# The start of a convolution block on eight cores: z of tile 0 ahead of the second half of b1, one filling matmul, four warm-ups, and pi's high part copied by ScalarE

**Trace summary.** One profiled execution on the slowest core, in us unless ns is written; L12 is line 12 of the kernel. 1 busy time (PEld: TensorE's weight loads), 2 busy tenths in 40 slices (PEclk: granted clock), 3 DMA queues, 4 the chain that ended last, 5 costly groups with the idle time before them and its releaser, 6 DMA issues.

```text
span 260.4 us, 3629 instructions; the slowest of 8 cores (258.1 to 260.4 us)
## 1 busy us (share of the span) xinstructions
PE 255.3 (98%) x1306; PEld 224.6 (86%) x1306; DVE 221.9 (85%) x341; ACT 176.3 (68%) x260; POOL 16.1 (6%) x21
## 2 busy tenths in 40 slices
PE   7989999999999999999999999999999999999995
PEld 5789999998888988888889888888898888888895
DVE  2467999999999999979799799797996999978332
ACT  4357998879649677597595785976857575656450
POOL 1000000002100100101001001010010010101000
PEclk9959999999999999999999999999999999999999
DMA  6999453221657363480762614106024042244421
GB/s 142 286 337 303 161 155 116 45 83 14 158 121 190 50 147 115 76 202 32 151 160 43 158 51 79 76 0 150 3 37 114 0 78 77 48 117 111 127 105 50
DMA packets 14520, 29.07 MB, mean 112 GB/s; under 512 B 1167, under 2 KB 12295, under 8 KB 14375
## 3 DMA queue, kind: packets, MB, share of 16 engines
q1 hardware_dynamic: 10960, 22.97, 29.5%
q0 software_dynamic: 3264, 5.74, 13.6%
q10 hardware_dynamic: 279, 0.14, 0.2%
HBM read 22.29 MB, written 6.55 MB: 111 GB/s over the span
## 4 chain that ended last, share of the span: by engine, by line
PE 98%; DVE 0%; issue 0%; POOL 0%; POOLq 0%
PE out_ps L330 40%; PE f_ps L330 28%; PE t_ps L330 13%; PE z_ps L350 10%; PE t_ps L473 2%; PE out_ps L438 2%; PE out_ps L465 1%; PE f_ps L455 1%; PE out_ps L415 1%; PE t_ps L446 1%; DVE x_sb L752 0%; DVE xres_sb L814 0%; POOL t_sb L901 0%; POOLq L966 0%
## 5 line engine op out<-in xcount | busy, mean ns | idle before, releaser
L789 DVE SCALAR_TENSOR_TENSOR acc_sb<-t_sb,vecs,acc_sb 128x480 f32<-128x480 f32 (+1 forms) x224 | 139.8, 691 | 1.4 <-ACT acc_sb L565 1.4
L591 ACT ACTIVATE g_sb<-f_ps,b 128x480 f32<-128x480 f32 (+1 forms) x56 | 35.7, 639 | 37.3 <-PE f_ps L330 37.2
L803 DVE TENSOR_TENSOR g_l<-g_sb,g_h 128x960 fp32r<-128x960 f32 (+1 forms) x28 | 31.1, 1110 | 18.2 <-ACT g_h L595 18.2
L330 PE MATMUL f_ps<-g_h,w_h 128*128 128x480 f32 (+1 forms) x112 | 42.3, 378 | 0.2 <-issue 0.2
L330 PE MATMUL f_ps<-g_h,w_l 128*128 128x480 f32 (+1 forms) x112 | 41.4, 370 | 0.0
L330 PE MATMUL out_ps<-g_l,w_h 128*128 128x480 f32 (+1 forms) x112 | 41.4, 369 | 0.0
L330 PE MATMUL out_ps<-g_h,w_l 128*128 128x480 f32 (+1 forms) x112 | 41.3, 369 | 0.0
L330 PE MATMUL f_ps<-g_l,w_h 128*128 128x480 f32 (+1 forms) x112 | 41.3, 369 | 0.0
L330 PE MATMUL out_ps<-g_h,w_h 128*128 128x480 f32 (+1 forms) x112 | 41.2, 368 | 0.0
L350 PEld LDWEIGHTS z_ps<-toep_sb,xw_sb 120*128 120x128 f32 (+1 forms) x224 | 28.8, 201 | 1.6 <-DMA xw_sb<-in_xw 0.9
L350 PE MATMUL z_ps<-toep_sb,xw_sb 120*128 120x120 f32 (+1 forms) x224 | 29.4, 286 | 0.7 <-DVE x_sb L752 0.7
(11 more groups left out here) (78 smaller groups left out, 354.2 us busy)
## 6 DMA issues: line engine op xcount, KB each, us to landing
xw_sb<-in_xw SPq DMA_DIRECT2D x12, 512.0 KB, 6.4
x_sb<-in_x SPq DMA_DIRECT2D x12, 480.0 KB, 7.3
out<-xres_sb SPq DMA_DIRECT2D x12, 480.0 KB, 3.1
xres_sb<-in_x POOLq DMA_DIRECT2D x11, 480.0 KB, 6.0
t_sb<-in_raw_w SPq DMA_DIRECT2D x1, 1024.0 KB, 12.5
xw_sb<-in_xw SPq DMA_DIRECT2D x2, 320.0 KB, 6.3
x_sb<-in_x SPq DMA_DIRECT2D x2, 320.0 KB, 7.1
g_sb<-in_raw_w SPq DMA_DIRECT2D x2, 256.0 KB, 3.9
```

Of the source, the lines that this page charges most:

```text
L330: ins = mm(dst, stat[i][a], mov[i][b], start=(first and i == 0 and p == 0), stop=(last and i == n - 1 and p == len(PASSES) - 1))
L591: activation(g2_sb[:, c, 0:npx(t)], f1_ps[c % 2][:, 0:npx(t)], ACT.Gelu, bias=b1[:, c:c + 1]).then_inc(gelu2_done, 1)
L789: stt(a, t1_rows(tiles, k, dh, dw), tap_w(dh, dw, k), a, ALU.mult, ALU.add) \
L803: tt(g2_l[:, two, 0:npx(t)], g2_sb[:, two, 0:npx(t)], g2_h[:, two, 0:npx(t)].bitcast(f32), ALU.subtract).then_inc(g2_l_done, 1)
```

**Old kernel.**

| what | value |
|---|---|
| time, median of 3 runs | 262.44 us (261.45 to 290.68) |
| time of the profiled execution | 262.17 us |
| its span, slowest core | 260.4 us (cores: 258.1 to 260.4) |
| TensorE busy (PE) | 255.3 us, 98% |
| VectorE busy (DVE) | 221.9 us, 85% |
| ScalarE busy (ACT) | 176.3 us, 68% |
| chain that ended last | PE 98% |
| DMA engines, 5 to 25 us, core 7 | mean busy share 0.92 to 1.05 |

**Computes.**

```python
h = batch_norm(x)
h = irfft2(rfft2(h) * (alpha_real + 1j * alpha_imag))     # 80 x 80, 256 channels
res2 = h
t = conv1x1(h, pi_w, pi_b)
y = gelu(dwconv3(t, dw_w, dw_b))
y = conv1x1(y, fpw_w, fpw_b)
y = gelu(conv1x1(y, ffn1_w, ffn1_b))
y = conv1x1(y, ffn2_w, ffn2_b)
h = conv1x1(y, po_w, po_b) + res2
out = conv1x1(h, post_w, post_b) + x
```

**Change tried.** TensorE does four warm-ups instead of five. z of tile 0 now comes ahead of the second half of b1's matmuls, and one more matmul on zeros (the same as a warm-up, of 256 columns, into a bank that nothing uses yet) comes between the two. The copy that makes pi's high part moves from VectorE to ScalarE, after w1's two copies and ahead of tile 0's affine. VectorE adds b1 after res2 and res_low of tile 0 instead of before them.

```diff
--- before.py
+++ after.py
@@ -34,7 +34,7 @@
 BANK = 512
 assert sum(TILE_ROWS) == H and ROWS == GROUPS * GROUP and NPX <= BANK
 assert all(r % GROUPS == 0 for r in TILE_ROWS)
-WARM_UP = 5
+WARM_UP, FILL = 4, 1
 FF_LAG, LAST_LAG = 4, 5
 
 UNITS = [(t,) for t in range(TILES)]
@@ -468,14 +468,18 @@
                 last.then_inc(w2_made, 1)
 
 
+            def keep_warm(n):
+                for _ in range(n):
+                    mm(t1_ps[0][:, 0:256], zeros[:, 0:128], zeros[:, 0:256], start=True, stop=True)
+
             pe.wait_ge(zeros_set, 1)
-            for _ in range(WARM_UP):
-                mm(t1_ps[0][:, 0:256], zeros[:, 0:128], zeros[:, 0:256], start=True, stop=True)
+            keep_warm(WARM_UP)
             make_w1(0)
             make_b1(0)
             make_w1(1)
+            z_stage(0)
+            keep_warm(FILL)
             make_b1(1)
-            z_stage(0)
             z_stage(1)
             t1_stage(0)
             z_stage(2, 0, 1)
@@ -609,6 +613,10 @@
                 act.wait_ge(w1_made, k + 1)
                 activation(w1_hl[0][:, k, :], out_ps2[:, k, :], ACT.Copy).then_inc(w1_copied, 1)
 
+            def copy_pi():
+                act.wait_ge(pi_loaded, 16)
+                activation(pi_hl[0][:, :, :], r_pi, ACT.Copy).then_inc(pi_split, 1)
+
             def copy_p():
                 act.wait_ge(p_made, 2)
                 activation(r_p[:, :, :].rearrange("p k n -> p (k n)"), p_ps, ACT.Copy).then_inc(p_copied, 1)
@@ -632,6 +640,7 @@
             bn_root()
             copy_w1(0)
             copy_w1(1)
+            copy_pi()
             affine(0)
             res_high(0)
             affine(1)
@@ -722,7 +731,6 @@
 
             def split_pi():
                 dve.wait_ge(pi_loaded, 16)
-                copy(pi_hl[0][:, :, :], r_pi[:, :, :]).then_inc(pi_split, 1)
                 dve.wait_ge(pi_split, 1)
                 tt(pi_hl[1][:, :, :], r_pi[:, :, :], pi_hl[0][:, :, :].bitcast(f32), ALU.subtract) \
                     .then_inc(pi_split, 1)
@@ -827,9 +835,9 @@
             split_w1(0)
             split_w1(1)
             split_pi()
-            take_b1()
             res2(0)
             res_low(0)
+            take_b1()
             res2(1)
             res_low(1)
             taps(0, 0, 8)
```

**Estimate beforehand.** TensorE, at 98% of the span, was taken to set the end. The slowest core's 260.4 - 2.3 + 0.4 = 258.5 us of span plus 1.8 us gave 260.3 us, set slightly higher at 260.6 us, range 259.2 to 262.6 us.

**After the run.** About level: a run takes 0.36% less time than it did.

The changed kernel takes 261.03 us, median of 18 executions, against 262.23 us for the kernel before, also of 18. The ratio is 0.9964 with a 95% interval of 0.9952 to 0.9977: faster by 0.36%, clear of the noise and far inside 2%.

The account below looks back on a forecast made before the run.

Parts of the forecast that it names:

- the gap costs the slowest core its clock: Before z of tile 1, TensorE's 0.74 us wait for res2 drops core 7's clock and costs it about 2.3 us.
- res2 of tile 0 comes about 0.5 us forward: On VectorE, moving the 0.42 us copy of pi and b1's two adds brings res2 forward by roughly 0.5 us.
- the gap shrinks to between nothing and 0.3 us: Before z of tile 1, the gap falls from 0.74 us to 0 to 0.3 us; every core keeps its clock.
- the earlier res2 hardly reaches the end: On core 3 tile 1's affine waits for x until 15.07 us, so the 0.5 us hardly reaches the end.
- The sum: Slowest core's span: 260.4 - 2.3 + 0.4 = 258.5 us, or 260.3 us of time with 1.8 us between span and time.
- the term of 0.4 us: In the slowest core's span, 0.4 us is added for cores whose loads land later.
- The forecast of 260.6 us: Whole kernel's time, a little above the sum because only two cores were read closely; range 259.2 to 262.6 us.
- The way to the other side: One warm-up less, TensorE runs dry waiting for weights or xw, gap exceeds 0.74 us, all cores lose clock: about 263.5 us.
- the feared 263.5 us: Kernel's time if the gap before z of tile 1 grows past 0.74 us and all cores fall to the lower clock.

**Why the prediction was right, and where its sizes were off.**

The main cause: in the kernel before, TensorE stood idle for 0.74 us ahead of z of tile 1 (its 16 matmuls for that tile, waiting for VectorE's res2 of tile 0), and in 28 of 32 executions at least one core had a long dip of its clock (0.988 or less over the span; in the profile 1.2 GHz from about 14 to past 20 us) and ended about 2 us later than the others (mean span 260.41 against 258.59 us). The time is that of the slowest core, so nearly every execution paid it. The change fills the gap, and such a core appeared in 2 of 17 executions. A short dip, below, is a mean clock of 0.989 to 0.995. With two filling matmuls in the gap alone, and no other part of the change, the kernel took 261.14 us against 262.28 us; with the change in place and a gap of about 0.57 us put back, by making TensorE wait for tile 0's res_low, it took 261.99 us.

- That the gap costs the slowest core its clock, about 2.3 us: right for that core. Core 7's affine of tile 1 started at 15.00 us and an undisturbed core ends 243.05 us after that, at 258.05 us; it ended at 260.4 us. The kernel could not gain as much: in the same execution core 2's affine started at 16.46 us, so with every clock kept core 2 would have set the end at an estimated 259.5 us. That TensorE, at 98% of the span, sets the end holds only from about 30 us on; before that the chain of a core that kept its clock runs through tile 1's x, ScalarE and VectorE.
- That res2 of tile 0 comes about 0.5 us forward: too small. It came from 13.51 to 12.41 us on core 7. The copy of pi and b1's two adds are 0.73 us of VectorE's time (0.42, 0.15 and 0.16 us), and the split of w1, which comes ahead of them on VectorE, began another 0.35 us earlier (10.38 in place of 10.73 us).
- That the gap shrinks to between nothing and 0.3 us, so that the clock stays up: nearly right. Six cores had none, two had 0.36 and 0.48 us. But the size of the gap is not the whole condition. With the filling matmul taken out of the changed kernel 20 of 40 cores had a dip, some of them with no gap at all; they were short, all but one, and the time was 261.24 us. With the matmul in place and tile 1's x loaded later, 32 of 80 had one. With the filling matmul, no core lost the clock in the profiled execution (all at 1.00), but "on every core" was too strong over many: 2 long and 10 short dips among 136.
- That the earlier res2 hardly reaches the end, since tile 1's affine waits for its x: right. Core 3, at the upper clock both times, went from 258.1 to 258.0 us. With that load moved behind another of 512 KB the time rose to 262.91 us, and on the six cores that kept the clock the span was again the affine's start plus 243.0 to 243.1 us.
- The sum, 260.4 - 2.3 + 0.4 = 258.5 us of span: the term of 0.4 us for cores whose loads land later was mis-sized. The slowest span was 259.0 us in the profiled execution and 259.2 us in the median over 17. From the 258.1 us of core 3, on which the sum rests, that is 1.1 us, because the slowest of eight landings of x counts: tile 1's affine started at 15.99 us on core 2 of the changed kernel, against 14.98 us on core 3. The forecast gain of 1.8 us was also taken from 262.44 us, the median of three, which over 18 executions was 262.23 us. Measured, the medians differ by 1.2 us. The forecast of 260.6 us had added 0.3 us to the sum's 260.3 us for cores not read; that came 0.4 us short of the measured 261.03 us.
- The way to the other side, a warm-up less that leaves TensorE dry and grows the gap: it did wait for weights, 0.20 us on core 7 ahead of w1's first half and 0.93 us on core 6 ahead of its second, but z of tile 1 had no gap behind it on either, and both kept the clock. A larger gap, 1.02 us, did come when TensorE's part of the change (four warm-ups, the new order, the filling matmul) was run without VectorE's and ScalarE's, through b1's adds and not through the loads, and the kernel then took 262.74 us. Three of eight cores kept the clock (0.999 or 1.000) even so, and the time stayed below the feared 263.5 us.

The parts are not additive. The part on VectorE and ScalarE alone (pi's copy on ScalarE, b1's adds after res_low) gave 260.94 us, the part on TensorE alone 262.74 us, and both 261.03 us. Filling the gap with matmuls on zeros or taking VectorE's work out of the way of res2 is each enough, and the second adds nothing to the time. Why the latter is enough is shown less well: most of its cores still waited 0.45 to 1.25 us, for the load of xw, yet 26 of its 27 dips were short. What the dropped warm-up does by itself was not tried.

**What to carry to other kernels.**

Where TensorE is busy for 98% of the span, compare the cores' granted clocks and spans before counting instructions: a gap under 1 us cost a core 2 us here and the kernel 1.2 us, and it showed in no busy share. Try to keep TensorE at work across each short wait, by useful work or by a matmul on zeros, and check that the reordered work is not itself what the awaited engine waits for. Once the clock is kept, look at the slowest core's first loads, since the time is the slowest of eight landings.

**What the runs showed of the hardware.**

- In the kernel before a TensorE gap of 0.74 us, with busy stretches on both sides, went with a fall to the lower clock on four of eight cores; cores 1, 3, 4 and 5 kept the clock with the same gap. The length of the gap does not decide it: with the gap put back into the changed kernel, three of the six cores with 0.56 or 0.57 us had a long dip and three none, and the two with 0.86 and 1.62 us had a short one. What decides it stays open.
- A dip needs no idle time: with VectorE's and ScalarE's part alone, two cores fell just after 14 us after more than 12 us without a break, the last of it one-column and narrow matmuls. Without the filling matmul 20 of 40 cores had a dip, with it 12 of 136, but with it and tile 1's x loaded later 32 of 80; what the matmul does for the clock is not settled by these.
- Dips came in two lengths: the short ones ended at 17 to 19 us, the long ones beyond 20 us. With a gap of 0.57 us put back 11 cores of 96 had the long one and 39 the short; with VectorE's and ScalarE's part alone 1 of 80 and 26. The long one moves the time most: 262.32 against 261.41 us for the executions of the kernel before with and without one (28 and 4). Short ones cost a core up to 1.1 us (core 6 of the kernel before, 259.7 us against 258.6 us), most of it hidden behind the slowest core. Why the one or the other comes was not settled.
- TensorE's idle time by itself cost nothing at this place: a core with a gap of 0.56 us and the upper clock still ended 243.05 us after its affine of tile 1 started.
